# A quarter of the adjacency columns transposed by TensorE in the first stage, with another mix of split and whole pairs

## What was changed

The columns are divided anew. The first 6144 are handled as before (kind V: 6 units of a group instead of 8, in a ring of 3 slots), with 6 of 8 pairs split instead of 5. The last 2048 are loaded over all 128 partitions in pieces of 512 rows by 512 columns (1 MiB, a ring of 2 slots); TensorE transposes a 512 x 128 block into a PSUM bank with four transposes, ScalarE rounds it from there, and VectorE subtracts (kind T). After every three V pairs comes one T block, so a group has 64 spots as before: 36 S, 12 F, 16 T. TensorE's transposes go 5 spots ahead of its products. The `x` rows of the V columns come in pieces of 1 KB (two rows side by side) instead of 512 B. All loads of both kinds are sent in the order in which their slots come free, half by each queue. `ab` has 6 buffers instead of 5, `wt` 2 instead of 3; `xhg` is gone (its values go to `y0`).

```diff
-    RING = 4
     Q = 32
     QUADS = P // Q
     HALVES = 2
     UR = BANK // HALVES
     MS = UR // Q
     WQ = 512
-    QUARTERS = N // (QUADS * WQ)
-    SBLOCKS = WQ // Q
-    UNITS = QUARTERS * HALVES
-    PAIRS = SBLOCKS // 2
-    SPOTS = UNITS * PAIRS
-    KINDS = "SFSSFSFS"
-    assert len(KINDS) == PAIRS and KINDS[0] == "S"
-    SPLITS, FULLS = KINDS.count("S"), KINDS.count("F")
-    S_BLOCKS, F_BLOCKS = 2 * SPLITS, 2 * FULLS
-    S_SPOTS, F_SPOTS = UNITS * SPLITS, UNITS * FULLS
-    VT, WT, TB = 4, 3, 5
-    assert UNITS % RING == 0 and GROUPS % 2 == 0
+    VL = 3
+    UNITS = VL * HALVES
+    PAIRS = WQ // Q // 2
+    KINDS = "SFSSSFSS"
+    assert len(KINDS) == PAIRS
+    S_PAIRS, F_PAIRS = KINDS.count("S"), KINDS.count("F")
+    V_COLS = VL * QUADS * WQ
+    T_BLOCKS = (N - V_COLS) // P
+    TW = 512
+    T_LOADS = (N - V_COLS) // TW
+    BPL = TW // P
+    SPOTS = UNITS * PAIRS + T_BLOCKS
+    kinds = []
+    for n in range(T_BLOCKS):
+        at_v = 3 * n
+        kinds += [KINDS[v % PAIRS] for v in range(at_v, at_v + 3)] + ["T"]
+    assert len(kinds) == SPOTS
+    V_SPOTS, S_SPOTS, F_SPOTS = UNITS * PAIRS, UNITS * S_PAIRS, UNITS * F_PAIRS
+    H_SPOTS = S_SPOTS + T_BLOCKS
+    V_RING, T_RING = 3, 2
+    VT, WT, TB, LAG = 4, 2, 6, 5
+    assert GROUPS % 2 == 0
...
-    x_squares = x.rearrange("(l q s w) f -> l q w s f", q=QUADS, s=SBLOCKS, w=Q)
+    adj_groups = adj.rearrange("(g a p) (c j) -> g c p a j", a=SUB, p=P, j=TW)
+    x_squares = x.rearrange("(l q s w t) f -> l q w s (t f)", q=QUADS, s=PAIRS, w=Q, t=2)
+    x_blocks = x.rearrange("(b p) f -> p b f", p=P)
...
-        a_ring = sb("a_ring", [P, RING * MS * WQ])
-
-        square_slot = a_ring[:, :].rearrange("p (s m w) -> p s m w", s=RING, m=MS)
+        V_SLOT, T_SLOT = MS * WQ, SUB * TW
+        a_ring = sb("a_ring", [P, V_RING * V_SLOT + T_RING * T_SLOT])
+
+        square_slot = a_ring[:, 0:V_RING * V_SLOT].rearrange("p (s m w) -> p s m w", s=V_RING, m=MS)
+        load_slot = a_ring[:, V_RING * V_SLOT:].rearrange("p (s a j) -> p s a j", s=T_RING, a=SUB)
...
-            xl = sb("xl", [P, QUARTERS, S_BLOCKS, F], F32R, L0)
+            xl = sb("xl", [P, VL * S_PAIRS * 2 + T_BLOCKS, F], F32R, L0)
             ab = sb("ab", [P, TB, 2, 2, UR], F32R, L0)
             vt = sb("vt", [P, VT, 2, UR], F32, L0)
             wt = sb("wt", [P, WT, 2, UR], F32, L0)
             xg = sb("xg", [P, BANK], F32, L0)
             hg = sb("hg", [P, BANK], F32, L0)
-            xhg = sb("xhg", [P, BANK], F32, L0)
+            y0 = sb("y0", [P, SUB, F], F32, L0)
...
+            at = dict(move=10, mix=12, summed=18, turn=11, add=21, stats=22, means=23, pool=22, norm=27, x1t=24,
+                      x1tm=33, heads=29, headm=39)
             WEIGHTS_AT = 16
+            X_ORDER = (0, VL, 1, 2)
+            X_AT = (8, 24)
+
+            def send_at(kind, n):
+
+                ring, per = (V_RING, PAIRS) if kind == "V" else (T_RING, BPL)
+                if n < ring:
+                    return -1
+                last = (n - ring + 1) * per - 1
+                return spot_of("SF", V_SPOTS, last) if kind == "V" else spot_of("T", T_BLOCKS, last)
+
+            def used_at(kind, n):
+                return spot_of("SF", V_SPOTS, n * PAIRS) if kind == "V" else spot_of("T", T_BLOCKS, n * BPL)
+
+            sends = sorted([(send_at("V", n), used_at("V", n), "V", n) for n in range(GROUPS * UNITS)]
+                           + [(send_at("T", n), used_at("T", n), "T", n) for n in range(GROUPS * T_LOADS)])
+
+            def send(eng, kind, n, side):
+
+                if kind == "V":
+                    if n >= V_RING:
+                        eng.wait_ge(v_turned, (n - V_RING + 1) * PAIRS)
+                    g, unit = divmod(n, UNITS)
+                    for q in range(side * QUADS // 2, (side + 1) * QUADS // 2):
+                        eng.dma_start(square_slot[q * Q:(q + 1) * Q, n % V_RING],
+                                      adj_squares[g, unit // HALVES, unit % HALVES, q]).then_inc(slot_in[n % V_RING], 16)
+                else:
+                    if n >= T_RING:
+                        eng.wait_ge(t_turned, (n - T_RING + 1) * BPL)
+                    g, c = divmod(n, T_LOADS)
+                    a = slice(side * SUB // 2, (side + 1) * SUB // 2)
+                    eng.dma_start(load_slot[:, n % T_RING, a], adj_groups[g, V_COLS // TW + c, :, a])\
+                        .then_inc(t_slot_in[n % T_RING], 16)
...
+                    if l == VL:
+                        sp.dma_start(x_raw[:, x_part(l)], x_blocks[:, V_COLS // P:]).then_inc(x_in[l], 16)
+                        return
                     for q in range(QUADS):
-                        sp.dma_start(x_raw[q * Q:(q + 1) * Q, l], x_squares[l, q, :, 0:S_BLOCKS]).then_inc(x_in[l], 16)
-                    for q in range(QUADS):
-                        sp.dma_start(xf[q * Q:(q + 1) * Q, l], x_squares[l, q, :, S_BLOCKS:SBLOCKS])\
-                            .then_inc(x_in[l], 16)
+                        rows = slice(q * Q, (q + 1) * Q)
+                        sp.dma_start(x_raw[rows, x_part(l)].rearrange("p (s t) f -> p s (t f)", t=2),
+                                     x_squares[l, q, :, 0:S_PAIRS]).then_inc(x_in[l], 16)
+                        sp.dma_start(xf[rows, l].rearrange("p (s t) f -> p s (t f)", t=2),
+                                     x_squares[l, q, :, S_PAIRS:PAIRS]).then_inc(x_in[l], 16)
...
+                x_piece(0)
+                first = [s for s in sends if s[0] < 0]
+                for _, _, kind, n in first:
+                    send(sp, kind, n, 0)
+                    if (kind, n) == ("V", 0):
+                        x_piece(VL)
+                    if (kind, n) == ("T", 0):
+                        weights()
+                    if (kind, n) == ("V", 1):
+                        x_piece(1)
+                x_piece(2)
+                rows_in(0)
+                rows, stores = 1, 0
+                for when, _, kind, n in sends[len(first):]:
+                    send(sp, kind, n, 0)
+                    if when >= rows * SPOTS + 16:
+                        rows_in(rows)
+                        rows += 1
+                    if when >= (stores + 1) * SPOTS + 36:
+                        x1_store(stores)
+                        stores += 1
...
                 def hi(g, k):
-                    i = s_spot(g, k)
-                    act.wait_ge(v_turned, g * SPOTS + k + 1)
-
+                    i = h_spot(g, k)
                     if i >= TB:
-                        act.wait_ge(multiplied, spot_of_s(i - TB) + 1)
-                    act.copy(ab[:, i % TB, :, 0, :], vt[:, i % VT]).then_inc(hi_done, 1)
+                        act.wait_ge(multiplied, spot_of("ST", H_SPOTS, i - TB) + 1)
+                    if kinds[k] == "S":
+                        act.wait_ge(v_turned, v_spot(g, k) + 1)
+                        act.copy(ab[:, i % TB, :, 0, :], vt[:, s_spot(g, k) % VT]).then_inc(hi_done, 1)
+                    else:
+                        n = t_spot(g, k)
+                        act.wait_ge(t_turned, n + 1)
+                        act.copy(ab[:, i % TB, :, 0, :], ps[:, T_BANKS[n % 2], :].rearrange("p (u n) -> p u n", u=2))\
+                            .then_inc(hi_done, 1)
...
+                for when, _, kind, n in sends:
+                    if when < 0:
+                        send(act, kind, n, 1)
+                for nth, l in enumerate(X_ORDER[:2]):
+                    x_hi(l, nth)
...
+                        if kinds[k] != "F":
                             hi(g, k)
-                        if k % PAIRS == 0 and g * UNITS + k // PAIRS + RING - 1 < GROUPS * UNITS:
-                            unit_load(g * UNITS + k // PAIRS + RING - 1)
-                        if g == 0 and k % (HALVES * PAIRS) == PAIRS and k // (HALVES * PAIRS) + 1 < QUARTERS:
-                            x_hi(k // (HALVES * PAIRS) + 1)
+                        for when, _, kind, n in sends:
+                            if when == g * SPOTS + k:
+                                send(act, kind, n, 1)
+                        if g == 0 and k in X_AT:
+                            x_hi(X_ORDER[2 + X_AT.index(k)], 2 + X_AT.index(k))
...
-                                  square_slot[:, n % RING, :, w:w + 2 * Q].rearrange("p m (s w) -> p s m w", s=2))\
+                                  square_slot[:, n % V_RING, :, w:w + 2 * Q].rearrange("p m (w t) -> p t m w", t=2))\
                         .then_inc(v_turned, 1)
+
+                def t_lo(g, k):
+                    i, n = h_spot(g, k), t_spot(g, k)
+                    dve.wait_ge(hi_done, i + 1)
+                    dve.tensor_tensor(ab[:, i % TB, :, 1, :], ps[:, T_BANKS[n % 2], :].rearrange("p (u n) -> p u n", u=2),
+                                      ab[:, i % TB, :, 0, :], ALU.subtract).then_inc(t_lo_done, 1)
...
+                def turn(g, k):
+                    n = t_spot(g, k)
```

(170 more changed lines are left out.)

52 lines of the change are left out of this document (26 added, 26 removed).

## The program it belongs to

```python
def layernorm(x): return (x - mean(x)) / sqrt(var(x) + 1e-5)          # over the features
x1 = layernorm(x + 0.9 * (adj @ x) + 0.1 * h)                          # first stage
H = x1 @ W.T + b;  s = H @ a_s;  r = H @ a_r                           # heads
e = leaky_relu(adj * s + adj * r.T, 0.2)                               # second stage
att = softmax(where(adj > 0, e, -9e15), axis=1)
out = layernorm(x1 + att @ H)
```

## Baseline

| what | value |
|---|---|
| time, median of 3 runs | 2463.96 us (2463.14 to 2475.31) |
| the profiled execution: its own time | 2455.11 us |
| the profiled execution: span | 2453.1 us |
| mean granted TensorE clock | 0.962 |
| TensorE busy | 2255.1 us (92%) |
| VectorE busy | 2020.0 us (82%) |
| ScalarE busy | 1820.4 us (74%) |
| GpSimd busy | 1333.1 us (54%) |
| first stage | about 0 to 1050 us |

### One profiled run, no edit

One profiled execution on the slowest core, in us unless ns is written; L12 is line 12 of the kernel. 1 busy time (PEld: TensorE's weight loads), 2 busy tenths in 40 slices (PEclk: granted clock), 3 DMA queues, 4 the chain that ended last, 5 costly groups with the idle time before them and its releaser, 6 DMA issues.

```text
span 2453.1 us, 41870 instructions
## 1 busy us (share of the span) xinstructions
PE 2255.1 (92%) x16709; PEld 2120.7 (86%) x16709; DVE 2020.0 (82%) x2433; ACT 1820.4 (74%) x1711; POOL 1333.1 (54%) x1031
## 2 busy tenths in 40 slices
PE   2788988888888888969999999999999999999998
PEld 2677777777777777869999999999999999999998
DVE  2677777777776767789999999999999999999995
ACT  1444444444444444489999999999999999999996
POOL 2788888888888888804333333433333333233332
PEclk8899999999999999989999999999999999999999
DMA  9999999999999999835555555555555555555552
GB/s 200 267 296 290 298 287 276 289 285 285 285 289 275 284 279 284 262 146 212 212 212 198 193 187 205 212 213 208 194 192 191 210 212 213 195 200 191 196 213 76
DMA packets 215043, 564.85 MB, mean 230 GB/s; under 512 B 16064, under 2 KB 48960, under 8 KB 182080
## 3 DMA queue, kind: packets, MB, share of 16 engines
q1 hardware_dynamic: 141120, 419.54, 53.7%
q10 hardware_dynamic: 69632, 134.23, 19.5%
q0 software_dynamic: 4096, 8.40, 1.0%
HBM read 553.72 MB, written 8.39 MB: 229 GB/s over the span
## 4 chain that ended last, share of the span: by engine, by line
PE 56%; DVE 0%; POOL 0%; ACT 0%; issue 0%; DVEq 0%; POOLq 0%; ACTq 0%
PE ps L843 38%; PE ps L831 18%; DVE t L764 0%; DVE t L192 0%; ACT t L729 0%; ACT t L184 0%; POOL o L706 0%; POOL out_x L709 0%; POOL rstd L702 0%; POOL ve L698 0%; DVE y L794 0%; DVE st L797 0%; DVE mv L799 0%; DVE rden L789 0%; DVE high L192 0%
## 5 line engine op out<-in xcount | busy, mean ns | idle before, releaser
L843 PE MATMUL ps<-Haug,pt 128*128 128x129 f32 x8192 | 1007.2, 275 | 0.0
L843 PEld LDWEIGHTS ps<-Haug,pt 128*128 128x128 f32 x8192 | 955.0, 191 | 7.3
L327 POOL TENSOR_TENSOR ab<-vt,ab 128x512 fp32r<-128x512 f32 x640 | 807.0, 1307 | 193.5 <-ACT ab L366 193.1
L366 ACT CAST ab<-vt 128x512 fp32r<-128x512 f32 x640 | 391.4, 619 | 538.8 <-DVE vt L459 525.3
L569 PE MATMUL ps<-ab,xh 128*128 128x512 f32 x1280 | 567.4, 470 | 144.7 <-POOL ab L327 143.8
L721 ACT COPY pt<-ps 128x1024 f32<-128x1024 f32 x448 | 683.3, 1525 | 9.2 <-PE ps L831 9.2
L184 ACT ACTIVATE t<-a_ring,leak_cols 128x2048 f32<-128x2048 f32 x256 | 648.4, 2534 | 4.5 <-PEq L199 4.5
L729 ACT ACTIVATE t<-t,shift_bias 128x2048 f32<-128x2048 f32 x256 | 648.0, 2531 | 3.8 <-DVE t L764 3.8
L698 POOL TENSOR_SCALAR ve<-mv 128x1 f32<-128x1 f32 x64 | 130.4, 2038 | 867.7 <-DVE mv L799 867.6
L459 DVE STREAM_TRANSPOSE vt<-a_ring 128x512 f32<-128x512 f32 x640 | 422.8, 676 | 196.3 <-DMA a_ring<-in_adj 170.9
L764 DVE SCALAR_TENSOR_TENSOR t<-a_ring,t 128x2048 f32<-128x2048 f32 x256 | 578.0, 2284 | 0.0
(11 more groups left out here) (57 smaller groups left out, 650.0 us busy)
## 6 DMA issues: line engine op xcount, KB each, us to landing
a_ring<-in_adj SPq DMA_DIRECT2D x256, 1024.0 KB, 5.4
a_ring<-in_adj ACTq DMA_DIRECT2D x256, 512.0 KB, 13.2
a_ring<-in_adj SPq DMA_DIRECT2D x256, 512.0 KB, 12.2
xg<-in_x SPq DMA_DIRECT2D x16, 256.0 KB, 24.0
hg<-in_L_gnn_h SPq DMA_DIRECT2D x16, 256.0 KB, 27.6
x_scratch<-x SPq DMA_DIRECT2D x16, 256.0 KB, 20.7
x1r<-x_scratch POOLq DMA_DIRECT2D x64, 64.0 KB, 2.8
out_x<-o POOLq DMA_DIRECT2D x64, 64.0 KB, 1.9
```

What stands on the lines that cost most here:

```text
L327: pool.tensor_tensor(ab[:, i % TB, :, 1, :], vt[:, i % VT], ab[:, i % TB, :, 0, :], ALU.subtract)\
L843: last = pe.matmul(ps[:, OUT + e, 0:HC], pt[:, q % 2, n * P:(n + 1) * P], Haug[:, blk, :], start=(blk == 0), stop=(blk == NB - 1))
```

## Expected

Only the first stage, 1040 us in 16 groups, could move, and loads ended last there most often. About 2 us less per group, 32 us in all, the start a few us either way, gave 2432 us, range 2375 to 2495 us.

## Measured

Run time went up by 3.6%.

The changed kernel takes 2555.72 us (median of 4 runs, 2554.82 to 2560.6) against 2464.02 us before: ratio 1.0365, 95% interval 1.0332 to 1.0398. It is 92 us slower, outside the predicted range.

What follows compares the result with a forecast made beforehand.

Steps and rivals of the forecast that it cites:

- about 2 us less per group, from better loads and fewer low-clock stretches: First stage, per group: net gain expected from loads and clock after all engine changes, about 2 us, 32 us in all.
- Better loads: First-stage loads: a quarter, now writing all partitions at once, nearer 365 GB/s than the mean of 287; 3 us per group.
- The strongest way to the other side: First stage: dry spells stay, TensorE, 4.6 us heavier per group, passes on 2 us; about 2496 us; chance of slower 0.28.
- the level forecast (60 to 61): First stage, TensorE's busy time per group: 4.6 us more in all, so 56 us become 60 to 61.
- GpSimd and VectorE: First stage, per group: GpSimd 36 subtractions instead of 40, 5.2 us less; VectorE's transposes and subtractions no change.
- the forecast gain of 32 us: First stage, 16 groups: about 2 us less per group, 32 us in all; chance of faster 0.55.

## Afterwards

### Why the prediction was wrong

The forecast was 2432 us, 32 us faster, with 2375 to 2495 us as its range. The kernel became 92 us slower, 2555.72 us.

**The main cause.** TensorE has to stop in every group for a sum that VectorE reaches too late. At its spot 11 TensorE transposes the product of the previous group; VectorE makes that sum at its own spot 18, behind the T blocks (those that TensorE transposes) of spots 11 and 15. TensorE stood 64.4 us over the whole run before these transposes, 4.3 us a group (between 100 and 1000 us 55.9 us, and 0.6 us in the kernel before). With the sum moved from spot 18 to spot 11, one number, the wait was 0.0 and the kernel took 2498.39 us, 57 us less. Two kernels on one chip that differ in this number alone (both with some of TensorE's products left out) took 2556.27 and 2497.46 us, 58.8 us apart.

A second defect is TensorE's lead: it transposes a T block only five spots before its product. With a lead of 7 spots and the early sum the kernel took 2478.21 us, on one chip 20 us less than with the early sum alone, ratio 1.0029 (0.9996 to 1.0062) to the kernel before. The two numbers together take back 78 of the 92 us, and no clear difference to the kernel before, timed beside it, is left. With the lead alone at 7 the kernel took 2508.32 us, and the wait for the sum was still 4.5 us a group.

**Why VectorE is late at the sum.** This part is read from single groups of two traces and not proven by a run. VectorE waits at each T block for ScalarE's cast, and ScalarE casts the block only behind the squares that VectorE has just transposed. With a lead of 5 a block lay transposed 1.9 us before its cast began, with a lead of 7 it lay 3.8 us, and VectorE waited 1.23 and 1.22 us: TensorE was not the late one there. With VectorE's subtraction one spot later, the only edit to the changed kernel, the wait for the sum was 3.0 us a group, but TensorE waited 54.0 us for loads in that trace. The change also moved TensorE's transposes of the product from spot 13 to spot 11. At 68.2 / 64 = 1.07 us a spot these two spots are worth some 2.1 of the 4.3 us by estimate; no run has the transposes at spot 13 with the sum at 18, so how much of the wait is due to this number and how much to the T blocks stays open.

The Trainium skill, "PSUM — Partial Sum Buffer", section "Engine vs sequencer instructions", says that the queues of ScalarE, VectorE and GpSimd are strict FIFO and that TensorE's products start and complete in program order. For VectorE the trace agrees: it stood idle 395.0 us before its T subtractions with square transposes behind them, before which it waited 0.0 us.

**The step that failed: "about 2 us less per group, from better loads and fewer low-clock stretches".** The forecast added up work per engine and the gain at the loads, and put at nothing the waits of one engine for the place of another in its program order. The runs showed 57 us for the wait for the sum and 20 us for the short lead in their place. The clock did rise as forecast (granted 0.91 to 0.97 between 400 and 700 us) and VectorE's wait for loads before its square transposes went from 170.9 us to 0.0. That was no gain: the loads were no longer awaited because everything behind them had become slower, 255 GB/s moved instead of 287.

**Better loads.** The term of 3 us per group rested on a T load, over all partitions, being nearer 365 GB/s. No run isolates it. Where kernels with T blocks were held up by loads, they drew 266 and 267 GB/s between 100 and 1000 us (in another job), not more than the 287 GB/s of the kernel before, so nothing here bears the term out.

**The strongest way to the other side, "TensorE, 4.6 us heavier per group, passes 2 us on" (2496 us, just outside the forecast's own range).** The direction came true, the mechanism did not. TensorE's busy time per group rose from 790.64 / 900 x 61.7 = 54.2 us to 804.65 / 900 x 68.2 = 61.0 us. That is the level forecast (60 to 61), but by luck: the base was set 2 us too high and the rise, 6.8 us, 2 us too low. Of these, 1.5 us are the transposes, at 158.0 / 1024 = 0.154 us each instead of 0.131 us. The rise is about as large as the 6.5 us by which a group grew, and it is tempting to take it for the cause. But with 32 of TensorE's products a group left out the changed kernel took 2556.27 us, with the early sum 2497.46 us, and with the longer lead besides 2476.71 us, beside 2555.72, 2498.39 and 2478.21 us with these products: no gain in any of the three that is clear of noise. The Trainium skill, "Perfetto Trace Analysis", section "Identifying the Most-Contended Engine", says that the busy share of matmul is not a good measure of how close a kernel is to roofline. This case agrees in so far: TensorE was busy 89% of the stretch from 400 to 700 us and its work was not what held it.

**GpSimd and VectorE.** 727.7 us instead of 807.0 us is 5.0 us less per group (5.2 forecast), and a T subtraction took 0.691 us as forecast. These terms were about right and gained nothing: GpSimd only waited longer, 372.5 us instead of 193.5 us.

**What stays open.** What bounds the first stage at 2478 us, and why the forecast gain of 32 us isn't there even with both numbers mended. The 14 us that the two numbers leave of the 92 are no measure of it: the kernel before itself had medians from 2462.45 to 2479.32 us on the chips used. In one longer execution of the kernel with early sum and longer lead (2499.34 us) TensorE waited 30.0 us for loads. With VectorE's subtraction one spot later as well, meant to remove the exchange of VectorE and ScalarE around each T block, the kernel took 2532.33 us and TensorE waited 109.2 us for loads between 100 and 1000 us. So little room was left before the loads, but the limit at 2478 us was not isolated. What the split mix (6 of 8) or the 1 KB pieces of `x` do by themselves was not run.

### What to carry to other kernels

When work moves to an engine whose result another engine then needs in its own program order, count the distance, not only the work: how many steps the producer is ahead, what the consumer must finish first, which engine stands between them and in what order it works, and whether a third stage placed by hand (here the sum at spot 18) now lies behind the new step. A lead of the producer alone need not help: here it left the wait for the sum at 4.5 us a group. Before adding up engine time, ask of the trace which engine's work could be left out without a change; one such run is cheap. And where loads are awaited before a change and not after, check the GB/s: if it fell, as here from 287 to 255, the loads did not get better, they were only asked for less.

### What the runs showed of the hardware

Two things were not expected.
- Loads that engines waited for came more slowly. Two kernels with early sum and longer lead have the same loads. One (with some of TensorE's products left out) waited 0.8 us for them between 100 and 1000 us and drew 280 GB/s, a median of 8.7 us to landing. The other (with VectorE's T subtraction one spot later, on another chip) had TensorE waiting 109.2 us for them and drew 266 GB/s, 12.4 us to landing. The kernel before, also held up by loads, had medians of 11.8 and 12.9 us on its two queues between 400 and 700 us, and swung between 200 and 365 GB/s. Why the rate falls was not found, and since the two kernels ran on different chips and the second has another order of work, a cause isn't shown.
- A stop of TensorE costs more than its length. The granted clock was 1.00 until the wait of 4.24 us above ended; when TensorE resumed it was 0.53 from 538 to 539 us and 0.50, the lower of its two levels, to 541 us, 0.77 in the next microsecond and then 1.00 again. The float32 pair that fell into it took 1.91 us; the one at 528.77 us, before the stop, took 1.03 us.
